# Maximum of q from its row, q and k copied earlier, filler matmuls at the end of a two-layer graph kernel

**Trace summary.** The page is one execution under the profiler, slowest core; times in us unless marked ns, Lnnn a source line. Parts: engine busy times, 40 slices in busy tenths (PEclk is TensorE's granted clock), DMA queues, the critical chain, the costliest instruction groups (busy, mean ns, idle before and its releaser), DMA issues. The chain is left out here.

```text
span 1204.7 us, 17496 instructions
## 1 busy us (share of the span) xinstructions
PE 1102.2 (91%) x6175; PEld 962.4 (80%) x6175; DVE 885.9 (74%) x2418; ACT 753.9 (63%) x1400; POOL 73.3 (6%) x107
## 2 busy tenths in 40 slices
PE   8988989998898999899898989899998998998998
PEld 6967878787787887788787878788878887887876
DVE  6758877768777678777678877778876678776575
ACT  5545666657666657666566657566666566666463
POOL 0000000000000000000000000000000000000000
PEclk9998999999998999899999989999998998999999
DMA  6111321221232222331221221322331312331211
GB/s 227 38 29 18 74 73 32 70 65 53 73 74 41 61 64 54 73 73 31 71 63 55 73 73 30 73 64 54 73 73 29 74 49 68 73 63 39 53 38 53
DMA packets 60023, 74.21 MB, mean 62 GB/s; under 512 B 25121, under 2 KB 33569, under 8 KB 59937
## 3 DMA queue, kind: packets, MB, share of 16 engines
q1 hardware_dynamic: 59936, 73.10, 24.6%
HBM read 56.04 MB, written 17.05 MB: 61 GB/s over the span
## 5 line engine op out<-in xcount | busy, mean ns | idle before, releaser
L343 PE MATMUL banks<-h2t_hi,ug_hi 128*128 128x256 f32 x320 | 113.3, 354 | 88.0 <-DVE v_lo L978 87.8
L343 PEld LDWEIGHTS banks<-h2t_hi,ug_hi 128*128 128x128 f32 x320 | 77.2, 241 | 99.7 <-DVE v_lo L978 99.7
L1029 DVE TENSOR_REDUCE q_max<-qk_rows 128x1 f32<-128x128 f32 x31 | 8.9, 286 | 142.6 <-DMA qk_rows<-qk_scratch 142.6
L934 POOL TENSOR_TENSOR rstd<-var_eps,minus_half 128x2 f32<-128x2 f32 x64 | 49.2, 768 | 993.6 <-DVE var_eps L991 993.6
L344 PE MATMUL banks<-h2t_lo,ug_hi 128*128 128x256 f32 x320 | 106.0, 331 | 0.0
L345 PE MATMUL banks<-h2t_hi,ug_lo 128*128 128x256 f32 x320 | 105.5, 330 | 0.0
L368 PE MATMUL banks<-pw_hi,gt_hi 128*128 128x512 f32 x248 | 100.2, 404 | 1.9 <-DVE pw_lo L1076 1.8
L675 ACT ACTIVATE h<-xt,shift,rstd 128x512 f32<-128x512 f32 x128 | 97.4, 809 | 6.3 <-DVE shift L1008 4.5
L343 PE MATMUL banks<-m_hi,h2t_hi 128*128 128x512 f32 x256 | 100.9, 394 | 0.0
L345 PE MATMUL banks<-m_hi,h2t_lo 128*128 128x512 f32 x256 | 100.3, 392 | 0.0
L369 PE MATMUL banks<-pw_lo,gt_hi 128*128 128x512 f32 x248 | 99.9, 403 | 0.0
(11 more groups left out here) (220 smaller groups left out, 3182.3 us busy)
## 6 DMA issues: line engine op xcount, KB each, us to landing
qk_rows<-qk_scratch SPq DMA_DIRECT2D x31, 576.0 KB, 4.9
xt<-in_x SPq DMA_DIRECT2D x32, 512.0 KB, 6.4
out_x<-result SPq DMA_DIRECT2D x31, 512.0 KB, 5.5
wcat<-rinv_scratch SPq DMA_DIRECT2D x31, 256.0 KB, 4.6
stage_b<-norm_scratch SPq DMA_DIRECT2D x31, 256.0 KB, 3.6
stage_a<-in_wl SPq DMA_DIRECT2D x4, 256.0 KB, 5.0
stage_b<-in_wg SPq DMA_DIRECT2D x1, 1024.0 KB, 8.9
yn<-in_wo_t SPq DMA_DIRECT2D x2, 256.0 KB, 8.9
```

The costliest lines, as they stand in the source:

```text
L343: nc.tensor.matmul(dst, lh, rh, start=(starts and n == 0), stop=False, skip_group_check=onto)
L934: nc.gpsimd.tensor_tensor(dst, src, minus_half[:, :], ALU.pow).then_inc(done, 1)
L1029: nc.vector.reduce_max(q_max[:, :], q_row, AX_X).then_inc(s.q_max_done, 1)
```

**Timings so far.**

| | before |
|---|---|
| time, median of 3 | 1208.05 us |
| time of the profiled execution | 1206.44 us |
| its span | 1204.7 us |
| mean granted TensorE clock, share of full speed | 0.959 |
| TensorE matmul busy | 1102.2 us (91%) |
| VectorE busy | 885.9 us (74%) |
| ScalarE busy | 753.9 us (63%) |
| GpSimd busy | 73.3 us (6%) |

**Computes.**

```python
h = relu(layernorm(x))                      # layer 0
q, k = wq @ h, wk @ h                       # rows of 512
s = leaky_relu(q[None, :] + k[:, None], 0.01)
att = softmax(s, axis=-1)                   # 512 x 512
x = x + relu(adj @ (h @ att.T) + bm[:, None])
h = relu(layernorm(x))                      # layer 1; rows are 256 nodes
z_l, z_g, v = h @ W_lang.T, h @ W_grav.T, h @ W_V.T
A_l = relu(cosine(z_l, z_l)) without its diagonal
A_g = exp(-squared_distance(z_g, z_g) / (2 sigma^2)) without its diagonal
K_l, K_g = A * adj divided by its row sums
x = x + ((w K_l + (1 - w) K_g) @ v) @ W_O.T
```

**Patch.** The partial maxima no longer go through DRAM: the maximum is taken of the 512 elements of q's row. Both copies of q and k out of PSUM stand ahead of the subtractions of g's low part (take_qk, split off low_gt), and on VectorE rows_of stands ahead of low_h2t. The splitting of h (high_h, low_h) moves out of the turn that makes h and into the next one, behind the weights' high and low parts. The copy of the second half of the output moves from the start of the following turn to the end of the same one. At the end of the last turn TensorE makes four matmuls ahead of the last transposes of K and four behind them, into a bank that is overwritten later. The diff is cut to the steady turn and the last turn; the first turn is changed alike.

```diff
@@ -169,8 +169,8 @@
         END_KT_BANK, END_OUT_BANK = 2, [3, 2]
         Q_ROW_BANK, K_ROW_BANK = 4, 7
 
-        qk_scratch = nc.dram_tensor("qk_scratch", [1, 2 * N + P], f32)
-        q_part, k_part, top_part = slice(0, N), slice(N, 2 * N), slice(2 * N, 2 * N + P)
+        qk_scratch = nc.dram_tensor("qk_scratch", [1, 2 * N], f32)
+        q_part, k_part = slice(0, N), slice(N, 2 * N)
         rinv_scratch = nc.dram_tensor("rinv_scratch", [P, FT], f32)
         norm_scratch = nc.dram_tensor("norm_scratch", [P, 2 * RT], f32)
 
@@ -253,14 +253,11 @@
 
             def write_qk(c):
                 sp.wait_ge(s.qk_done, FT * (c.n + 1))
-                sp.dma_start(qk_scratch[0, 0:2 * N].rearrange("(s p j) -> p s j", p=P, j=FT), qk[:, :, :],
+                sp.dma_start(qk_scratch[0, :].rearrange("(s p j) -> p s j", p=P, j=FT), qk[:, :, :],
                              allow_slow_non_contiguous=True).then_inc(s.qk_out, 16)
-                sp.wait_ge(s.q_top_done, c.n + 1)
-                sp.dma_start(qk_scratch[0, top_part].rearrange("(p s) -> p s", s=1), q_top[:, :],
-                             allow_slow_non_contiguous=True).then_inc(s.qk_out, 16)
 
             def read_qk(c):
-                sp.wait_ge(s.qk_out, 32 * c.n)
+                sp.wait_ge(s.qk_out, 16 * c.n)
                 sp.dma_start(qk_rows[:, :], qk_scratch[0, :].partition_broadcast(P)).then_inc(s.qk_in, 16)
 
             def write_rinv(c):
@@ -463,11 +460,15 @@
                         [(kt_hi[:, m, rs], kt_lo[:, m, rs], v_hi[m][:, :], v_lo[m][:, :])
                          for m in range(RT)]).then_inc(s.out_done, 1)
 
+            def spin(dst, count):
+
+                for n in range(count):
+                    nc.tensor.matmul(bank[dst][:, :], m_lo[:, 0, 0:P], m_lo[:, 0, :], start=True, stop=True)
+
             def warm_up():
 
                 pe.wait_ge(s.warm_ready, 1)
-                for n in range(WARM_UPS):
-                    nc.tensor.matmul(bank[WARM_BANK][:, :], m_lo[:, 0, 0:P], m_lo[:, 0, :], start=True, stop=True)
+                spin(WARM_BANK, WARM_UPS)
 
             def part_of_u(u, stage, d, k):
                 last = nc.tensor.matmul(bank[U_BANK[u][d]][:, d * P:N], stage[:, k, d * P:(d + 1) * P],
@@ -656,7 +657,11 @@
                 mix_at_end(e, 0)
                 mix_at_end(e, 1)
                 values(b, 1)
+                pe.wait_ge(s.al_done, b.n + 1)
+                pe.wait_ge(s.dist_done, b.n + 1)
+                spin(LAST_OUT_BANK[0], 4)
                 transpose_last_k(b)
+                spin(LAST_OUT_BANK[0], 4)
                 pe.wait_ge(s.v_lo_done, RT * B)
                 mix_last(b, 0)
                 mix_last(b, 1)
@@ -869,8 +873,9 @@
                 c, a, d, e = after(b, 1), after(b, 2), after(b, 3), after(b, -1)
                 if b.n > 1:
                     high_v(e, 1)
-                    copy_out(after(e, -1), 1)
                 high_pw(c, 0, FT)
+                if adj:
+                    high_h(a)
                 high_tl(b, 0)
                 sort_norms(e)
                 high_tl(b, 1)
@@ -890,7 +895,6 @@
                 high_h2t(c)
                 if norm0:
                     normalised(d, xt[d.x], (h, s.h_done), 0, s.shift1)
-                    high_h(d)
                 if adj:
                     exps(a)
                     exp_row(a)
@@ -898,10 +902,10 @@
                 act.wait_ge(s.out_done, RT * b.n)
                 high_v(b, 0)
                 copy_out(e, 0)
+                copy_out(e, 1)
 
             def last_turn(b, e):
                 high_v(e, 1)
-                copy_out(after(e, -1), 1)
                 sort_norms(e)
                 high_tl(b, 0)
                 high_tl(b, 1)
@@ -1012,12 +1016,16 @@
                 dve.wait_ge(s.h_hi_done, RT * (a.n + 1))
                 nc.vector.tensor_tensor(h_lo[:, :, :], h[:, :, :], f(h_hi[:, :, :]), ALU.subtract).then_inc(s.h_lo_done, RT)
 
+            def take_qk(c, pairs):
+                for i, pair in enumerate(pairs):
+                    j = 2 * i
+                    dve.wait_ge(s.gt_hi_done, FT * c.n + j + 2)
+                    nc.vector.tensor_copy(qk[:, :, j:j + 2].rearrange("q s j -> q j s"),
+                                          pair[:, :, C:CQ]).then_inc(s.qk_done, 2)
+
             def low_gt(c, pairs, first=0):
                 for i, pair in enumerate(pairs):
                     j = 2 * (first + i)
-                    dve.wait_ge(s.gt_hi_done, FT * c.n + j + 2)
-                    nc.vector.tensor_copy(qk[:, :, j:j + 2].rearrange("q s j -> q j s"),
-                                          pair[:, :, C:CQ]).then_inc(s.qk_done, 2)
                     nc.vector.tensor_tensor(gt_lo[:, j:j + 2, 0:C], pair[:, :, 0:C], f(gt_hi[:, j:j + 2, 0:C]),
                                             ALU.subtract).then_inc(s.gt_lo_done, 2)
 
@@ -1045,7 +1053,7 @@
 
             def rows_of(c):
                 dve.wait_ge(s.qk_in, 16 * c.n)
-                max_of_q(c, qk_rows[:, top_part])
+                max_of_q(c, qk_rows[:, q_part])
                 clamp_row(c, qk_rows[:, k_part])
                 bias_of_exps(c)
                 clamp_col(c)
@@ -1329,7 +1338,6 @@
                 minus_mean_rstd(d, 0, s.rstd1, s.shift1)
                 low_h2t(c)
                 rows_of(a)
-                low_h(d)
                 low_v(b, 1)
                 weights_p(a, 0, FT)
                 sum_p(a, 0, 2)
@@ -1341,6 +1349,8 @@
                 sum_p(c, 2, FT)
                 low_p(c, 0, 2)
                 low_p(c, 2, FT)
+                if adj:
+                    low_h(a)
                 low_t(b, 0, s.tl_hi_done, banks23, s.tl_lo_done)
                 low_t(b, 1, s.tg_hi_done, banks01, s.tg_lo_done)
                 kernels(e)
@@ -1355,13 +1365,12 @@
                 residual(c, 1)
                 statistics2(c)
                 if adj:
+                    take_qk(a, GT_PAIRS)
                     low_gt(a, GT_PAIRS[0:1])
                 aggregate2(c)
                 combine(e)
                 if adj:
                     low_gt(a, GT_PAIRS[1:2], 1)
-                if adj:
-                    top_q(a)
                 minus_mean_rstd(c, 1, s.rstd2, s.shift2)
                 if norm0:
                     statistics1(d)
@@ -1370,11 +1379,9 @@
                 norms_of(b)
                 if norm0:
                     minus_mean_rstd(d, 0, s.rstd1, s.shift1)
-                low_h2t(c)
                 if adj:
                     rows_of(a)
-                if norm0:
-                    low_h(d)
+                low_h2t(c)
                 if adj:
                     weights_p(a, 0, FT)
                 low_v(b, 0)
```

More of the change, by code:

```diff
@@ L112, in graph_layers_kernel @@
         b_col = sb("b_col", [P, FT])
-        qk_rows = sb("qk_rows", [P, 2 * N + P])
+        qk_rows = sb("qk_rows", [P, 2 * N])
         r_row = sb("r_row", [P, N])
@@ L1215, in _ @@
             aggregate1(batch(1))
+            take_qk(FIRST, FIRST_GT_PAIRS)
             low_gt(FIRST, FIRST_GT_PAIRS)
@@ L1249, in _ @@
             statistics2(FIRST)
+            take_qk(batch(1), GT1_PAIRS)
             low_gt(batch(1), GT1_PAIRS[0:1])
@@ L1252, in _ @@
             low_gt(batch(1), GT1_PAIRS[1:2], 1)
-            top_q(batch(1))
             mask_u(1, 2)
```

**Effect.** New time over old: 0.8778, so faster.

The changed kernel takes 1062.38 us (median of 8 runs, 1061.53 to 1062.81), where the kernel before took 1210.02 us in the runs beside it. The ratio is 0.8778, with a 95% interval of 0.8764 to 0.8793.

What follows compares the result with a forecast made beforehand. TensorE, stalled for v_lo in steady turns, was taken as the bound. Its 87.8 us of waiting plus most of 49 us of clock made 130 us at most; nine tenths taken, 1208 - 118 = 1090 us, range 1068 to 1130.

Steps and rivals of the forecast that it cites:

- The late landing: q_top's write lands 7.1 us after issue, q and k's after 2.2; without it most of VectorE's 142.6 us wait goes.
- strongest case for slower: Write of q and k also lands late, so rows_of delays the next projection some 2 us a turn; 1260 us; slower 0.05.
- What bounds a turn: In steady turns TensorE bounds the kernel, waiting 87.8 us for v_lo; the granted clock then falls, about 49 us.
- The sum: Over the run, 87.8 us of TensorE waiting plus most of 49 us of clock; nine tenths of 130 us at most.
- ceiling of 130 us: Most that the whole run could gain, from TensorE's waiting and most of the clock loss: 130 us.
- the two terms: TensorE's 87.8 us of waiting for v_lo, and about 49 us for the lowered granted clock over the run.
- waits that would return: Some waits removed by the change were expected to return, so nine tenths of the 130 us was taken.
- The new orders: q and k leave before the first subtraction of g's low part, some 1.5 us sooner; h2's low part about 1.5 later.
- only moves to the next turn: Splitting h was listed under small added work, as merely moving to the next turn; no size given.
- The last turn's matmuls: The eight matmuls at the end change the time by under 1 us.

**Why the forecast had the direction right and the size wrong.**

The kernel became 147.6 us faster, from 1210.0 to 1062.4 us, because the maximum of q no longer makes a trip of its own through DRAM. Its write, 128 pieces of 4 bytes, landed 7.1 us after issue in the median, and the row of q and k could only be read behind it. With that write taken out alone, and every order left as before, the kernel took 1065.0 us. With a write of 128 pieces of 4 bytes put back into the changed kernel it took 1174.2 us, and with pieces of 16 bytes 1064.2 us.

- **The late landing, right.** The forecast named the maximum's write as the slow one, 7.1 us against 2.2 us for that of q and k, and expected VectorE's 142.6 us of waiting for the row to go. It went entirely. Its strongest case for slower, that the write of q and k would land late as well, did not come: that write landed after 2.1 us.
- **What bounds a turn, wrong.** The forecast said that TensorE bounds the steady turns, with a stall for V's low part and then a lower clock as two costs. In truth a turn was a loop beside TensorE. In the turn looked at VectorE worked 23.9 us from one row to the issue of the next write, the write took 7.4 us, the read 4.9 us, and the sum is the 36.2 us of a turn. TensorE's stall and low clock were where it had time to spare. When matmuls filled part of the stall, the clock rose from 0.95 to 0.98 and the time stayed at 1226.9 against 1226.5 us. When only h's splitting moved from the shadow of the exponentials to a later place in VectorE's list, the kernel became 29.4 us slower, though the weights and V's low part came no later behind the row.
- **The sum, too small.** With the 4-byte write gone the loop no longer sets the turn, and TensorE does, busy without a gap: 31.5 us a turn, about 4.7 us less. Over 30 turns that is some 140 of the 143.9 us by which the two profiled spans differ. The forecast's sum of stall and clock came near this because it measured how far TensorE was from its own work. It was cut twice. A ceiling of 130 us was taken where the two terms, 87.8 and 49 us, made 137, and a tenth was taken off for waits that would return (nine tenths of 130 are 117, where the forecast has 118). These two steps took 19 of the 30 us by which the forecast fell short. No waits returned: TensorE waits 0.3 us for V's low part and has no gap in 866 us. TensorE's idle time fell by 91.0 us (1204.7 - 1102.2 before, 1060.8 - 1049.3 after) and its busy time by 52.9 us. The forecast counted 87.8 and most of 49 for the two, less the tenth.
- **The new orders, over-credited.** The forecast put the early copies of q and k among the reasons, at 1.5 us a turn. Alone, with the 4-byte write kept, they sent the write out 2.0 us sooner in the turn looked at and gave 58.0 us; on top of the removal nothing shows (1062.4 us for the whole change against 1065.0 us for the removal alone, measured beside different runs of before; on the chip of the latter the changed kernel took 1064.2 us with a 16-byte write added). That the splitting of h "only moves to the next turn" was no neutral step in the old loop, as its 29.4 us show. That it costs nothing now, because VectorE has slack beside TensorE, is inferred from these times and was not tried alone.
- **The last turn's matmuls, not tested.** They stand where TensorE waited 0.7 and 1.0 us before, and their effect was put under 1 us. No run tried them alone, and none tried the copy of the output alone.

The Trainium skill's page "Perfetto Trace Analysis", section "Identifying the Most-Contended Engine", takes the engine with the highest occupancy for the bottleneck, with other measures for TensorE. In the profile before, TensorE had the highest shares by either, 91% for matmuls and 80% for weight loads, where VectorE had 74%. Here the measurement decides otherwise: 79.7 us of added matmuls on TensorE changed nothing, and about 1 us of added length a turn in VectorE's loop changed the time by 2.5%.

**What to carry to other kernels.**

Look for the loop before adding up stalls: follow one value once round a turn (here from the row to the next row), and see whether each piece starts as soon as the one before it ends. If they all do, only what lies on the loop counts, even where another engine is busier, and an operation that stands in the shadow of a wait costs time when it is moved out of it. When the loop is cut, expect the next limit to set the turn: here TensorE's own 31.5 us. Keep 4-byte pieces off a round trip through DRAM: compute a maximum again from data that makes the trip anyway, or send wider pieces.

**What the runs showed of the hardware.**

- A write to DRAM in 128 pieces of 4 bytes landed 7.0 to 7.7 us after issue, in the medians of the five kernels that had one. Put back into the changed kernel, such a write took 7.7 us; in the same place one of 128 pieces of 16 bytes took 2.6 us, and only the width of the pieces, and so of the scratch, differed between those two. The DMA engines were idle for most of the wait. The windows of the kernel before, while its queue waited for such a write from 584.3 to 593.0 us (last columns: DMA share, GB/s):

```profile
587.00:590.00 3.00, 3.00 (x24) 2.77 (x23) 2.03 (x12) 1.97 (x4) 0.69 (x1) 1.00 0.00 0
590.00:593.00 3.00, 3.00 (x15) 2.42 (x14) 0.95 (x1) 2.25 (x4) 0.00 (x0) 1.00 0.00 0
```

  No DMA traffic shows in these last 6 us, so the time seems to lie between the last byte and the semaphore. The Trainium skill's "Perfetto Trace Analysis", section "DMA Instruction — HWDGE (DVE, Sync)", says that the semaphore update waits for the write to be confirmed, and that this "can cause a surprisingly long delay especially when the write target is HBM". The windows agree with it. The Trainium skill's "DMA: Bandwidth & Descriptors", section "Specifications", states that transfers under 512 bytes are done by read-modify-write. Both sizes here are under it and differ by 5 us, so that rule alone does not part them; what does was not tried.
- The kernel before took 1208.8 us on one chip and 1226.5 us on another, and the kernels without the 4-byte write 1062.4 to 1065.0 us in all sets of runs. On the chip with 1226.5 us, the 4-byte writes landed after 7.7 us in both traces that have them (the changed kernel with such a write put back, and the kernel before with added matmuls). On the chip with 1208.8 us they landed after 7.0 us with h's splitting moved and 7.2 us with the copies of q and k moved, and in the trace of before after 7.1 us. An estimate from that, 0.6 us by 30 turns, is 18 us, the size of the difference; it was not tested.
